# Layer 3 of an expert stage: one block per group of tokens, or one part behind each step

**Profiler page.** The page is one execution under the profiler, slowest core; times in us unless marked ns, Lnnn a source line. Parts: engine busy times, 40 slices in busy tenths (PEclk is TensorE's granted clock), DMA queues, the critical chain, the costliest instruction groups (busy, mean ns, idle before and its releaser), DMA issues.

```text
span 350.1 us, 10940 instructions
## 1 busy us (share of the span) xinstructions
PE 333.8 (95%) x4767; PEld 218.9 (63%) x4767; DVE 184.4 (53%) x300; ACT 164.8 (47%) x294; POOL 57.2 (16%) x129
## 2 busy tenths in 40 slices
PE   8899999989999999999997999996999999999993
PEld 4478998977777777777765767653544435444531
DVE  0322338645355656544556445552756667667673
ACT  1222464444445555454465435533565657445631
POOL 0000020404222232223302121100201101110100
PEclk9699999999999999999999999998999999999998
DMA  8999880010000000000000400000000700000001
GB/s 216 405 391 368 351 341 25 3 33 2 4 2 3 2 4 2 3 2 5 2 2 2 112 16 3 2 2 0 2 0 3 144 19 21 30 32 2 30 32 60
DMA packets 10626, 23.41 MB, mean 67 GB/s; under 512 B 4892, under 2 KB 7236, under 8 KB 9556
## 3 DMA queue, kind: packets, MB, share of 16 engines
q1 hardware_dynamic: 8098, 21.56, 17.7%
q10 hardware_dynamic: 2482, 1.16, 1.4%
HBM read 20.58 MB, written 2.13 MB: 65 GB/s over the span
## 4 chain that ended last, share of the span: by engine, by line
PE 89%; DVE 5%; DMA 3%; issue 1%; ACT 1%; SPq 0%; ACTq 0%; DVEq 0%
PE bank L709 87%; DMA x_sb<-in_x 3%; PE bank L1036 2%; DVE rstd L522 1%; DVE s_t L486 1%; DVE h2w L650 1%; DVE o_sb L514 1%; DVE x_t L524 0%; ACT w_t L356 0%; PE bank L886 0%; ACT std L369 0%; SPq L184 0%; DVE y_sb L658 0%; DVE var L664 0%; DVE o_ln L673 0%
## 5 line engine op out<-in xcount | busy, mean ns | idle before, releaser
L356 ACT ACTIVATE w_t<-bank 128x512 f32<-128x512 f32 x64 | 34.7, 595 | 59.5 <-PE bank L709 59.4
L709 PE MATMUL bank<-x_sb,a_w 64*64 64x256 f32 (+1 forms) x1024 | 58.8, 380 | 0.9 <-DMA x_sb<-in_x 0.9
L650 DVE SCALAR_TENSOR_TENSOR h2w<-bank,nb,w_bc 128x512 f32<-128x512 f32 x64 | 45.1, 746 | 25.5 <-PE bank L709 25.1
L709 PEld LDWEIGHTS bank<-x_sb,a_w 64*64 64x64 f32 x1024 | 48.3, 136 | 10.2 <-issue 2.4
L514 DVE TENSOR_TENSOR o_sb<-bank,dup 128x512 f32<-128x512 f32 x64 | 41.1, 684 | 24.4 <-PE bank L709 24.3
L709 PE MATMUL bank<-h,w_s 64*64 64x512 f32 x256 | 43.9, 594 | 0.4 <-DVE h2w L650 0.4
L709 PE MATMUL bank<-x_t,w_s 64*64 64x512 f32 x256 | 41.9, 603 | 0.0
L425 ACT ACTIVATE h<-bank,scb 128x512 f32<-128x512 f32 x32 | 24.9, 778 | 32.7 <-PE bank L709 32.7
L486 DVE COPY s_t<-bank 64x256 f32<-64x256 f32 x32 | 19.6, 612 | 37.9 <-PE bank L709 37.6
L332 ACT ACTIVATE s_t<-bank 64x256 f32<-64x256 f32 x32 | 19.9, 623 | 41.1 <-PE bank L709 40.8
L344 ACT ACTIVATE q_sb<-bank 128x512 f32<-128x512 f32 x64 | 34.9, 607 | 4.0 <-PE bank L709 4.0
(11 more groups left out here) (102 smaller groups left out, 339.6 us busy)
## 6 DMA issues: line engine op xcount, KB each, us to landing
x_sb<-in_x SPq DMA_DIRECT2D x8, 1152.0 KB, 9.2
x_sb<-in_x SPq DMA_DIRECT2D x8, 896.0 KB, 11.8
w_bc<-w_dram SPq DMA_DIRECT2D x4, 512.0 KB, 7.0
result<-o_ln SPq DMA_DIRECT2D x8, 256.0 KB, 2.1
g_bc<-in_L_ffn_g ACTq DMA_DIRECT2D x1, 256.0 KB, 15.2
s_bc<-in_L_ffn_v ACTq DMA_DIRECT2D x1, 256.0 KB, 15.5
wg<-in_L_tok_W ACTq DMA_DIRECT2D x2, 72.0 KB
wg<-in_L_tok_W SPq DMA_DIRECT2D x2, 72.0 KB
```

The lines of the kernel that those rows point to most:

```text
L356: nc.scalar.activation(dst, bank[w_bank[j]][:, :].rearrange("p (k h t) -> p k h t", k=2, h=HP), ACT.Copy).then_inc(w_done, 1)
L650: nc.vector.scalar_tensor_tensor(h2w[:, n % 2, j, ep, :], bank[z2_ring[i % 3]][:, :], nb2[:, ep:ep + 1], w_bc[:, ep, cols], ALU.max, ALU.m ...
L709: return nc.tensor.matmul(o, lhs_t, rhs, start=start, stop=stop, skip_group_check=True)
```

**Timings so far.**

- median of 3 runs: 351.6 us (349.92 to 353.42)
- profiled execution: 351.93 us, span 350.1 us
- TensorE matmul busy: 333.8 us, 95% of the span, granted clock 0.982
- VectorE busy: 184.4 us, 53%
- ScalarE busy: 164.8 us, 47%
- GpSimd busy: 57.2 us, 16%
- chain that ended last: PE 89%, DVE 5%, DMA 3%, issue 1%, ACT 1%
- TensorE busy in 260 to 340 us: 80.0 of 80 us, at granted clock 1.00
- VectorE, ScalarE busy in 260 to 340 us: 51.8 and 45.9 us

**Reference program.**

```python
def ffn(x, ...):
    feat = jnp.mean(x, axis=0)                       # mean over the batch
    w = softmax(feat @ Wr + br, axis=-1)             # gates, one set per token
    h = jnp.einsum('bfd,edh->bfeh', x, W1) + b1      # layer 1
    h = relu(bn(h, g1, be1, m1, v1))
    h = jnp.einsum('bfeh,ehk->bfek', h, W2) + b2     # layer 2
    h = relu(bn(h, g2, be2, m2, v2))
    y = jnp.einsum('bfeh,ehd->bfed', h, Wo) + bo     # layer 3
    return jnp.einsum('bfed,fe->bfd', y, w)
h = layernorm(h + attn(h)); h = layernorm(h + ffn(h))
```

**Patch.** Layer 3 becomes one call per step: in step s, behind layer 2, TensorE does the two matmuls of layer 3 for step s - 2, and the last two steps follow at the end. The accumulation in `y_bank` over the four pairs of a group stays, and so does the place of everything on VectorE: the read of `y_bank` (`residual(n - 1)`) stands in the second step of a group, behind the layer norm of the group before. The three results for the gates of the second half go to `t_bank`: gate rows in step 7 in place of 8, and bias rows in step 8 in place of 12.

```diff
@@ scalar
-                if s == 12:
-                    bias_rows(1, y_bank)
+                if s == 8:
+                    bias_rows(1, t_bank)
@@ vector
                 if s == 4:
-                    logits(1, y_bank)
+                    logits(1, t_bank)
                 if s == 6:
                     gates(1)
-                if s == 8:
-                    gate_rows(1, y_bank)
+                if s == 7:
+                    gate_rows(1, t_bank)
                 if n >= 2 and ep == 1:
                     out_variance(n - 2)
                     out_scale(n - 2)
@@ tensor
-            def layer3(n):
-                if n == 0:
-                    pe.wait_ge(lg_done, 2)
-                else:
+            def layer3(s):
+                n, ep = s // EP, s % EP
+                if ep == 0 and n:
                     pe.wait_ge(y_done, n)
-                if n == 1:
-                    pe.wait_ge(gt_done, 2)
-                if n == 2:
-                    pe.wait_ge(wbo_done, 2)
-                for ep in range(EP):
-                    pe.wait_ge(h2w_done, 2 * (EP * n + ep) + 2)
-                    for j in range(2):
-                        last = mm(bank[y_bank][ROWS[j], :], wo_c[:, ep, :], h2w[:, n % 2, j, ep, :], start=(ep == 0),
-                                  stop=(ep == EP - 1))
-                last.then_inc(y_mm, 1)
+                pe.wait_ge(h2w_done, 2 * s + 2)
+                for j in range(2):
+                    last = mm(bank[y_bank][ROWS[j], :], wo_c[:, ep, :], h2w[:, n % 2, j, ep, :], start=(ep == 0),
+                              stop=(ep == EP - 1))
+                if ep == EP - 1:
+                    last.then_inc(y_mm, 1)
 
             def out_rows(n):
                 pe.wait_ge(y_done, n + 1)
                 if n:
                     pe.wait_ge(o_ready, n)
+                else:
+                    pe.wait_ge(wbo_done, 2)
@@ tensor, the loop over steps
                 if s == 4:
-                    logits(1, y_bank)
+                    logits(1, t_bank)
+                if s == 7:
+                    gate_rows(1, t_bank)
                 if s == 8:
-                    pe.wait_ge(y_done, 1)
-                    gate_rows(1, y_bank)
-                if s == 12:
-                    pe.wait_ge(y_done, 2)
-                    bias_rows(1, y_bank)
+                    bias_rows(1, t_bank)
                 if n >= 2 and ep == 1:
                     out_rows(n - 2)
-                if n >= 1 and ep == 1:
-                    layer3(n - 1)
+                if s >= 2:
+                    layer3(s - 2)
                 if s == NS - 2:
                     out_rows(NF - 2)
-            layer3(NF - 1)
+            layer3(NS - 2)
+            layer3(NS - 1)
             out_rows(NF - 1)
```

**Predicted.** The prediction took TensorE to bound the expert stage; excursions +7, even pace -3.5, filled waits at the start -1.3 and the new bank wait +2 were summed to +4, so 355 us, range 350 to 360.

**Effect.** Slower: a run takes 2.2% more time than it did.

| | before | with the change |
|---|---|---|
| median | 351.01 us (349.92 to 353.42, 4 runs) | 359.36 us (357.34 to 359.54, 4 runs) |
| ratio of the means | | 1.0215, 95% interval 1.0149 to 1.0281 |
| profiled execution: time, span | 351.93, 350.1 us | 359.54, 357.7 us |
| granted clock, mean | 0.982 | 0.979 |
| last `x_t` of the normalization, start (the expert stage's mark) | 250.6 us | 252.1 us |

The interval lies wholly above 1%, but on both sides of 2%: that the change makes the kernel slower is clear, that it does so by over 2% is not.

The account below looks back on a forecast made before the run.

Parts of the forecast that it names:

- TensorE bounds the stage, so the sum goes by its sequence: Expert stage: waits run through TensorE's matmuls almost without a break; only its own sequence counts, 11.81 us per four-step group.
- An excursion to 128-row tiles and back costs 0.30 us: TensorE, expert stage: going from 64-row to 128-row tiles and back costs about 0.11 + 0.14 + 0.05 = 0.30 us.
- 24 more excursions, +7 us: TensorE, expert stage: the change adds 24 trips from 64-row to 128-row tiles and back, +7 us.
- The even pace recovers 0.5 us in seven groups, -3.5: Layers 1 and 2: evenly paced steps recover most of 0.5 us lost to lagging ScalarE and VectorE, seven groups, -3.5 us.
- Layer 3 fills TensorE's wait at the stage's start, -1.3: Stage start: layer 3 from step 2 on fills TensorE's waits where the last normalization holds up layer 2, -1.3 us.
- The new wait for the bank's read, 0.35 us in six groups, +2: Group's first layer 3 waits for VectorE's bank read: 4.15 us against 3.8 of TensorE's work, 0.35 in six groups, +2.
- The end gains nothing: End of the expert stage: no gain, as TensorE had no gap there.

**Why the prediction was right, and where its sum was not.**

It said 355 us, between 350 and 360, and slower by over 1% as the likeliest; measured were 359.36 us, near the upper end. The main cause of the 6.1 us that the expert stage lost is twofold. First, layer 3 between the steps makes TensorE change from 64-row to 128-row tiles and back in every step: each such excursion costs 0.30 us over the matmuls' own 0.86, and there are 18 more of them, 5.4 us. With layer 3 cut to 64-row tiles a group of four steps fell by 1.07 us. Second, layer 3 of a group's first step has to wait until VectorE has read the bank that the previous group filled: with that read put ahead of the layer norm the stage took 102.1 us from the last normalization to the end, against 105.6 for the change as made and 99.5 before, so this wait cost 3.5 us. Against these stand 3.4 us that the kernel before lost at the ends of its bursts of layers 1 and 2 and the changed one doesn't.

- **TensorE bounds the stage, so the sum goes by its sequence.** Right. The matmul work was the same, and a group of four steps went from 11.81 to 12.72 us through what stands between the matmuls. It can be added up: three more excursions, +0.90; the wait, +0.49; the loss of 0.51 at the end of a burst (a run of layers 1 and 2 with nothing between), gone: +0.88, and +0.91 was measured.
- **An excursion to 128-row tiles and back costs 0.30 us.** Right in size. After the change a step takes 2.88 us, where three layer calls beside their own shape are 2.58. With layer 3 cut to 64-row tiles (half of its contraction left out, the same columns streamed) a group fell from 12.22 to 11.15 us and the time from 354.35 to 345.62, both with the bank's read put first; 0.17 of the 1.07 us may be an overlap of layers 3 and 1 that this cut allows. So it is the shape and not the place. The Trainium skill says the same in "TensorEngine Tiling (Array Packing)", Tiling Modes, under Key Properties: a change of tiling mode, not of the tile alone, drains TensorE. By that rule, the trace agrees: 0.30 us for there and back.
- **24 more excursions, +7 us.** Wrong in number. I took each of the 32 calls of layer 3 beyond the old 8 blocks. But a call that stands beside other work on 128 rows makes no full excursion of its own, and the gates' three results and the transposes are such work. Counted in the order of TensorE, the runs of 128-row work are 12 before and 30 after: 18 more, or +5.4 us. In a regular group it was right (three more). The count of 18 leaves out a smaller cost: four calls beside gate results or transposes of another shape took 1.01 us to the next start and not 0.86, 0.6 us in all.
- **The even pace recovers 0.5 us in seven groups, -3.5.** The gain was real: in the kernel before, six bursts lose 0.51 to 0.56 us each and the last layer 2 loses 0.3 (1.33 us to the next start, 1.02 after the change), 3.4 in all. Its reason was given as ScalarE and VectorE lagging behind because they starved during the block, and for ScalarE the trace bears it out. Idle for 2.95 us until the layer 1 behind the block, it freed its first bank at 302.25, and the second half of the next layer 1 started at 302.30, 0.19 us behind its first half. The kernel with two calls of layer 3 behind every second step (353.55 us) shows more: a burst of only two steps still loses 0.29 us when the shape changes behind it, twice in a group, where one burst of four steps lost 0.51. The loss comes once per burst and not once per step, and of the bursts seen only single steps are free of it.
- **Layer 3 fills TensorE's wait at the stage's start, -1.3.** This step failed. From the last normalization to the logits it took 5.9 us before and 8.0 after, and two calls of layer 3 with their excursions are 2.3: the gain was 0.2 us. The first call stands behind the very layer 2 that waits, so it can't go into its gap.
- **The new wait for the bank's read, 0.35 us in six groups, +2.** The mechanism was right, down to the order on VectorE and the six groups, and the size was too small. It set 4.15 us to the end of the read, from the transposes' start, against 3.8 of TensorE's own work; measured were 4.06 to the start of layer 3, and 3.56 with the read put first, so it was TensorE's side that was set too long. The wait is 0.49 us in each regular group (307.17 in place of 306.68) and 1.04 in the first, where ScalarE loads a table of functions (1.28 us) ahead of its square root; 3.5 us in all by the run with the read put first.
- **The end gains nothing.** Right in size, but not for the reason given, that TensorE had no gap there: before its last transposes it waits 0.80 us for VectorE's sum in the kernel before, and 0.79 in the changed one.
- **The gates' new bank and steps** were taken as free, and alone on the kernel before they left the stage at 99.4 us, against 99.5.

The terms as the traces have them, +5.4, +3.5, -3.4 and -0.2, make +5.3 us, against 6.1 in the stage. Of the 0.8 us between, 0.6 are the four calls beside other shapes, and 0.2 stay unassigned. The prediction's own terms make +4.2, so 355.8 us from 351.6 and not 355. The profiled executions are 7.6 us apart, 3.4 more: the start (1.1), the wait (1.5), 1.5 us from ahead of the stage, the bursts (0.1) and the 0.8 just named, with the count of excursions working the other way (1.6). That the range held is in part luck: with 18 excursions the same sum would have been 354 us, and a range as wide, moved down by the same 1.6 us, would have ended below the measured 359.36.

**What to carry to other kernels.**

Count the changes of tile shape in TensorE's order, not the calls: a small matmul of another row count between two of its neighbours cost 0.30 us here whether it streamed two matmuls or eight, so work of the odd shape belongs in one block. Beside work that shares only its rows it still paid 0.15 us. When an accumulating bank has a single buffer, shortening the distance between its last write and its next first write turns the reader's place in its own engine's order into a critical wait; put that read ahead of work that nobody waits for. If layer 3 is to be spread all the same, the read put first brings back more than half of the loss.

**What the runs showed of the hardware that was not expected.**

The clock in unchanged code moved the time as much as a part of the change. Windows of the changed kernel, ahead of the stage (busy time and records of PE, PEld, DVE, ACT, POOL, then the granted clock, DMA share and GB/s):

```profile
188.00:192.00 4.00, 1.79 (x28) 0.90 (x20) 3.67 (x7) 2.25 (x5) 0.72 (x1) 1.00 0.00 0
192.00:196.00 4.00, 4.00 (x29) 2.12 (x30) 1.13 (x2) 1.09 (x2) 0.00 (x0) 0.57 0.02 4
```

and of the kernel before:

```profile
188.00:192.00 4.00, 1.79 (x34) 1.02 (x27) 3.34 (x6) 2.57 (x6) 0.72 (x1) 1.00 0.00 0
192.00:196.00 4.00, 4.00 (x62) 2.42 (x64) 1.47 (x3) 1.12 (x3) 0.00 (x0) 1.00 0.04 8
```

TensorE waits 2.2 us for the gates in both, busy 1.79 of 4 us. Behind the wait the granted clock stayed at 1.00 (the upper level, 2.4 GHz) in one and fell to a mean of 0.57 in the other, close to the lower level of 1.2 GHz: 62 matmul records against 29 in the same 4 us. At 0.57, 4 us lose 0.43 x 4 = 1.7 us, and 1.5 us is what the changed kernel was late at the stage's mark. The kernel before ranged from 348.46 us at a mean clock of 0.998 to 353.64 at 0.978. At like clocks the two kernels compare better than by their medians: 359.2 to 359.5 us at 0.979 against 353.2 to 353.6 at 0.978, some 6 us, as in the stage. Why one execution fell to the lower level behind the same wait and the other didn't, no run shows.

The second thing: TensorE's two row halves can run apart. By the single records of the kernel with two calls of layer 3 behind every second step, matmuls on one half of the rows start at 309.32, 309.75 and 310.18 us, and those on the other at 309.51, 309.99 and 310.42 (which half is which follows from the kernel's order). Within a burst, layers 1 and 2 keep the pace of 0.86 us from start to start while a layer lasts 1.26 to 1.33 us in place of 1.04 to 1.09 (ends are modelled); the later half's delay does not slow that pace, and shows in the starts only where the shape changes (0.29 us behind two steps, 0.51 behind four).
